# A WKV recurrence inside a two-layer decoder: empty-state columns in the scans, sums accumulated on TensorE, biases on ScalarE, and the two samples run one behind the other

**Profiler page.** The page is one execution under the profiler, slowest core; times in us unless marked ns, Lnnn a source line. Parts: engine busy times, 40 slices in busy tenths (PEclk is TensorE's granted clock), DMA queues, the critical chain, the costliest instruction groups (busy, mean ns, idle before and its releaser), DMA issues. The chain is left out here.

```text
span 494.4 us, 6450 instructions; the slowest of 8 cores (492.0 to 494.4 us)
## 1 busy us (share of the span) xinstructions
PE 375.1 (76%) x2320; PEld 226.5 (46%) x2320; DVE 267.4 (54%) x565; ACT 174.7 (35%) x472; POOL 116.0 (23%) x188
## 2 busy tenths in 40 slices
PE   4789798989699999999985899994297981003564
PEld 2458575756245444444442666652196640002231
DVE  0133324242368575577542337766817539997864
ACT  2312222223047566556541465511116602202430
POOL 1101111112124332424421133333510005521001
PEclk9879799999999999999998799989588986555959
DMA  8993000000099900000000983413900000000001
GB/s 204 240 370 134 1 1 0 1 0 1 0 297 300 322 40 2 1 0 1 1 0 5 302 310 98 131 30 90 309 11 2 1 0 0 1 0 0 0 1 42
DMA packets 7718, 40.20 MB, mean 81 GB/s; under 512 B 1844, under 2 KB 2632, under 8 KB 4808
## 3 DMA queue, kind: packets, MB, share of 16 engines
q1 hardware_dynamic: 7688, 39.79, 26.2%
HBM read 39.26 MB, written 0.53 MB: 80 GB/s over the span
## 5 line engine op out<-in xcount | busy, mean ns | idle before, releaser
L781 POOL TENSOR_SCALAR px<-px,xinv 128x512 f32<-128x512 f32 x64 | 43.1, 691 | 75.2 <-DVE xinv L702 75.2
L697 DVE TENSOR_REDUCE xmax<-xs 128x1 f32<-128x512 f32 x64 | 41.0, 683 | 26.9 <-PE xs L589 26.9
L647 ACT ACTIVATE px<-xs,xmax 128x512 f32<-128x512 f32 x64 | 43.6, 687 | 32.1 <-DVE xmax L697 32.1
L597 PEld LDWEIGHTS xt<-identf,px 128*128 128x128 f32 x256 | 28.5, 141 | 21.4 <-issue 19.4
L597 PE MATMUL xt<-identf,px 128*128 128x128 f32 x256 | 34.2, 275 | 3.8 <-ACT pT L641 3.4
L457 POOL TENSOR_SCALAR pa<-pa,ainv 128x128 f32<-128x128 f32 x32 | 11.3, 372 | 90.4 <-DVE ainv L434 90.4
L589 PE MATMUL xs<-kx,qx 64*128 64x512 f32 x128 | 31.8, 615 | 0.7 <-ACT qx L657 0.7
L612 PE MATMUL xo<-pT,vx 128*64 128x512 f32 x128 | 30.8, 604 | 0.9 <-DVE x L727 0.9
L271 PE MATMUL y<-wo,oaT 128*128 128x512 f32 x64 | 29.0, 596 | 0.8 <-DVE oaT L438 0.8
L361 ACT ACTIVATE pa<-pa,amax 128x128 f32<-128x128 f32 x32 | 12.4, 390 | 46.7 <-DVE amax L430 46.7
L1416 PE MATMUL bank<-identf,kT_no 128*128 128x128 f32 x8 | 2.2, 435 | 33.5 <-DVE kT_no L1772 33.5
(11 more groups left out here) (311 smaller groups left out, 816.5 us busy)
## 6 DMA issues: line engine op xcount, KB each, us to landing
d<-dram_d_in SPq DMA_DIRECT2D x2, 4096.0 KB, 29.0
w_rows<-dram_w_in SPq DMA_DIRECT2D x8, 1024.0 KB, 6.6
wo<-dram_wo_in SPq DMA_DIRECT2D x1, 4096.0 KB, 32.2
wk<-dram_wk_in SPq DMA_DIRECT2D x2, 1024.0 KB, 13.1
wv<-dram_wv_in SPq DMA_DIRECT2D x2, 1024.0 KB, 16.7
wq<-dram_wq_in SPq DMA_DIRECT2D x1, 1536.0 KB, 12.6
rows<-dram_rows_in SPq DMA_DIRECT2D x1, 1280.0 KB, 27.8
early_square<-dram_agg_in SPq DMA_DIRECT2D x1, 1024.0 KB, 5.6
```

Source lines behind the costliest of these rows:

```text
L597: mm = pe.transpose(xt[e].t[:, m * 128:(m + 1) * 128], px[:, t % 4, e, m * 128:(m + 1) * 128], ident[:])
L647: act.activation(px[:, t % 4, e, :], bank.t[:], ACT.Exp, bias=xmax[:, t % 4, e:e + 1], accum_out=xsum[:, t % 4, e:e + 1]).then_inc(bank.dr ...
L697: dve.tensor_reduce(xmax[:, t % 4, e:e + 1], bank.t[:], X, ALU.max, negate=True).then_inc(x_max[e], 1)
L781: pool.tensor_scalar(tile, tile, xinv[:, t % 4, e:e + 1], 1.0, ALU.mult, ALU.mult).then_inc(x_norm[e], 1)
```

**Timings so far.**

- Time, median of 3 runs: 499.31 us (499.28 to 500.78)
- The profiled execution: time / span of its slowest core: 496.33 us / 494.4 us
- Spans of the 8 cores: 492.0 to 494.4 us
- PE busy: 375.1 us, 76%
- DVE busy: 267.4 us, 54%
- ACT busy: 174.7 us, 35%
- POOL busy: 116.0 us, 23%

**Task.**

```python
x = _layernorm(x + _L1_attn_ref(x, ...))                              # "norm4"
x = _layernorm(x + _L1_xattn_ref(16, 128, 512, w, u, x, ctx_2048))    # the recurrence, "norm5"
x = _layernorm(x + _L1_ffn_ref(x, w1, w2))                            # quantised feed-forward, "norm6"

def _wkv(w, u, k, v):          # k = x, v = ctx_2048; per feature, along the tokens
    def step(carry, kv_t):
        p, q, o = carry
        kt, vt = kv_t
        no = jnp.maximum(o, u + kt)
        A = jnp.exp(o - no)
        E = jnp.exp(u + kt - no)
        y = (A * p + E * vt) / (A * q + E)
        no2 = jnp.maximum(w + o, kt)
        A2 = jnp.exp(w + o - no2)
        E2 = jnp.exp(kt - no2)
        return ((A2 * p + E2 * vt, A2 * q + E2, no2), y)
    # p = q = 0 and o = -1e38 before the first token

def _L1_ffn_ref(x, w1, w2):    # bitlinear: activations rounded to 8-bit steps by the row's largest value
    h = new_gelu(bitlinear(x, w1))      # 512 -> 2048
    return bitlinear(h, w2)             # 2048 -> 512
```

**Patch.** The chunks get a column of their own for the empty state: `kk`, `vv`, `on`, `pn`, `qn` and `decay` are 4 x 129 columns wide, column 0 of each chunk holding the very negative value or zero, so the tables `reset` and `wreset` fall away and the scans run over 516 columns. ScalarE adds the bonus `u` as a per-partition bias while it drains the bank (`running`), and the decay `w` as a bias of the exponential, both in four pieces of 128 columns. With `d = uk - o`, the two factors of the output are exp(-relu(d)) and exp(-relu(-d)), so the maximum `no` falls away. The two sums `A*q + E` and `A*p + E*v` are no longer added by VectorE or GpSimd: TensorE turns both summands and accumulates them in one bank each (`turned_sum`), and VectorE takes the reciprocal and the quotient from there, with tokens on the rows. GpSimd keeps only small operations in the recurrence. From "states" on the order of the parts is a new one, with sample 1 behind sample 0 on every engine.

```diff
@@ -1290,10 +1290,12 @@
 
 
 PARTS = ("gate mix mixed_norm norm3 queries keys1 scores weights values turned heads output norm4 keys running exponents "
-         "differences states quotient recurrent norm5 up largest down norm6").split()
+         "differences states quotient norm5 up largest down norm6").split()
 ORDER = [(part, b) for part in PARTS[:PARTS.index("queries")] for b in range(B)]
 ORDER += [("queries", 0), ("keys1", 0), ("queries", 1), ("scores", 0), ("keys1", 1), ("scores", 1), ("weights", 0), ("weights", 1)]
-ORDER += [(part, b) for part in PARTS[PARTS.index("values"):] for b in range(B)]
+ORDER += [(part, b) for part in PARTS[PARTS.index("values"):PARTS.index("states")] for b in range(B)]
+ORDER += [("states", 0), ("quotient", 0), ("states", 1), ("norm5", 0), ("quotient", 1)]
+ORDER += [("up", 0), ("norm5", 1), ("largest", 0), ("up", 1), ("down", 0), ("largest", 1), ("norm6", 0), ("down", 1), ("norm6", 1)]
 
 
 def take_turns(program):
...
-        wreset = sb("wreset", [128, NC, T])
-        reset = sb("reset", [128, NC, T])
+        T1 = T + 1
+        decay = sb("decay", [128, NC, T1])
...
-        kk_ = each_sb("kk", [128, D])
+        kk_ = each_sb("kk", [128, NC, T1])
...
-        v1 = each_sb("v1", [128, D])
+        v1 = each_sb("v1", [128, NC * T1])
...
-        vv = each_sb("vv", [128, D])
-        on, pn, qn = (each_sb(n, [128, D + 1]) for n in ("on", "pn", "qn"))
-        p_h = each_sb("p_h", [128, 4 * D])
+        vv, on, pn, qn = (each_sb(n, [128, NC, T1]) for n in ("vv", "on", "pn", "qn"))
+        p_h = each_sb("p_h", [128, 2 * D + 2 * NC * T1])
...
+        def flat(tile):
+            return tile[:].rearrange("p c t -> p (c t)")
+
+        def current(tile):
+            return tile[:, :, 1:T1]
+
+        def previous(tile):
+            return tile[:, :, 0:T]
+
+        def kept_and_new(b):
+
+            return [p_h[b][:, 2 * D + n * NC * T1:2 * D + (n + 1) * NC * T1].rearrange("p (c t) -> p c t", c=NC) for n in range(2)]
+
+        def past_and_now(b):
+
+            return [of_hidden(p_h[b], n) for n in range(2)]
+
+        def of_chunk(ap, c):
+            return ap[:, c * T:(c + 1) * T]
...
-                yield "quotient"
-                pe.wait_ge(done.sem, done.at(0, "y"))
-                turn(k1, "wkv", kT_no[b][:])
+                yield "states"
+                def turned_sum(bank, use, parts):
+
+                    pe.wait_ge(bank.drained, bank.empty(0, use))
+                    for n, (sem, value, tile) in enumerate(parts):
+                        pe.wait_ge(sem, value)
+                        for m in range(NC):
+                            cols = slice(m * 128, (m + 1) * 128)
+                            mm = pe.matmul(bank.t[:, cols], tile[:, cols], ident[:], start=(n + m == 0), stop=(n == 1),
+                                           skip_group_check=True)
+                    mm.then_inc(bank.filled, 1)
+
+                turned_sum(k2, "den", ((scalar_did.sem, scalar_did.at(0, "now"), past_and_now(b)[1]),
+                                       (done.sem, done.at(0, "aq"), kT_no[b])))
+                turned_sum(k1, "num", ((done.sem, done.at(0, "ev"), x3T_uk[b]), (done.sem, done.at(0, "ap"), qT_before[b])))
                 yield "norm5"
                 pe.wait_ge(done.sem, done.at(0, "bound"))
                 turn(k2, "xq", xq[b][:])
@@ -1534,7 +1567,8 @@
 
                 act.activation(tg[:, b, :], tg[:, b, :], ACT.Tanh, scale=0.5).then_inc(*mine.did("tanh"))
                 yield "mixed_norm"
-                drain(k2, "vT", vv[b][:])
+                act.wait_ge(k2.filled, k2.full(0, "vT"))
+                act.activation(current(vv[b]), chunks(k2.t[:]), ACT.Copy).then_inc(k2.drained, 1)
                 yield "norm3"
                 drain(k3, "x3T", x3T_uk[b][:])
                 yield "weights"
@@ -1552,13 +1586,30 @@
                 yield "heads"
                 drain(k1, "inv", heads[b][:])
                 yield "keys"
-                drain(k0, "kT", kk_[b][:])
+                act.wait_ge(k0.filled, k0.full(0, "kT"))
+                if b == 0:
+                    act.wait_ge(set_up, 1)
+                act.activation(current(kk_[b]), chunks(k0.t[:]), ACT.Copy).then_inc(*mine.did("kk"))
+                yield "running"
+                for c in range(NC):
+                    op = act.activation(of_chunk(x3T_uk[b][:], c), of_chunk(k0.t[:], c), ACT.Identity, bias=wu[:, c:c + 1])
+                op.then_inc(k0.drained, 1)
                 yield "exponents"
-                act.wait_ge(done.sem, done.at(0, "a2"))
-                act.activation(p_h[b][:, 2 * D:4 * D], p_h[b][:, 2 * D:4 * D], ACT.Exp).then_inc(*mine.did("expn"))
+                kept, new = kept_and_new(b)
+                act.wait_ge(done.sem, done.at(0, "zero"))
+                act.wait_ge(done.sem, done.at(0, "s"))
+                for c in range(NC):
+                    op = act.activation(kept[:, c, 1:T1], of_chunk(qT_before[b][:], c), ACT.Exp, bias=ww[:, c:c + 1])
+                op.then_inc(*mine.did("a2"))
+                act.wait_ge(done.sem, done.at(0, "e2"))
+                act.activation(current(new), chunks(heads[b][:]), ACT.Exp).then_inc(*mine.did("e2"))
                 yield "differences"
-                act.wait_ge(done.sem, done.at(0, "e"))
-                act.activation(p_h[b][:, 0:2 * D], p_h[b][:, 0:2 * D], ACT.Exp).then_inc(*mine.did("expo"))
+                past, now = past_and_now(b)
+                act.wait_ge(done.sem, done.at(0, "d"))
+                act.activation(past, kT_no[b][:], ACT.Relu)
+                act.activation(now, kT_no[b][:], ACT.Relu, scale=-1.0).then_inc(*mine.did("relu"))
+                act.wait_ge(mine.sem, mine.at(0, "relu"))
+                act.activation(p_h[b][:, 0:2 * D], p_h[b][:, 0:2 * D], ACT.Exp, scale=-1.0).then_inc(*mine.did("now"))
                 yield "norm5"
                 drain(k2, "xq", xqT[b][:])
                 yield "up"
@@ -1573,26 +1624,20 @@
 
         @block.gpsimd
         def _(pool):
-            cst = Steps(ctx, nc, "constants_gpsimd", "power reset z r resets")
+            cst = Steps(ctx, nc, "constants_gpsimd", "power")
             pool.memset(power[:], -0.5).then_inc(*cst.did("power"))
-            pool.memset(reset[:], 0.0).then_inc(*cst.did("reset"))
-            for b in range(B):
-                for tile in (on, pn, qn):
-                    mm = pool.memset(tile[b][:, 0:1], 0.0)
-            mm.then_inc(*cst.did("z"))
             pool.tensor_copy(of_head[:], ident[0:H1, 0:H1].rearrange("p (h o) -> p h o", o=1).to_broadcast([H1, H1, D1]))\
                 .then_inc(heads_table, 1)
-            pool.wait_ge(cst.sem, cst.at(0, "z"))
-            pool.memset(reset[:, :, 0:1], NEVER).then_inc(*cst.did("r"))
-            def decay_table():
-
-                pool.wait_ge(cst.sem, cst.at(0, "r"))
-                pool.tensor_tensor(wreset[:], reset[:], per_feature(ww), ALU.add).then_inc(*cst.did("resets"))
-                pool.wait_ge(cst.sem, cst.at(0, "resets"))
-                pool.sem_inc(set_up, 1)
+
+            def tables():
+
+                for b in range(B):
+                    pool.memset(vv[b][:, :, 0:1], 0.0)
+                    pool.memset(kk_[b][:, :, 0:1], NEVER)
+                pool.memset(decay[:, :, 0:1], NEVER)
+                pool.tensor_copy(current(decay), per_feature(ww)).then_inc(set_up, 1)
 
             def sample(b):
-                k0 = banks[b][0]
                 done, mine = vector[b], gpsimd[b]
 
                 def deviation(n, eps):
@@ -1609,26 +1654,10 @@
                 pool.wait_ge(done.sem, done.at(0, "x3"))
                 pool.tensor_tensor(base[b][:], res[b][:], bo, ALU.add).then_inc(*mine.did("x3b"))
                 if b == B - 1:
-                    decay_table()
+                    tables()
                 yield "output"
                 deviation("4", 1e-5)
-                yield "keys"
-                pool.wait_ge(k0.drained, k0.read(0, "kT"))
-                pool.tensor_tensor(chunks(x3T_uk[b][:]), chunks(kk_[b][:]), per_feature(wu), ALU.add).then_inc(*mine.did("uk"))
-                yield "running"
-
-                pool.wait_ge(done.sem, done.at(0, "on"))
-                pool.tensor_tensor(qT_before[b][:], on[b][:, 0:D], reset[:].rearrange("p c t -> p (c t)"), ALU.add)\
-                    .then_inc(*mine.did("before"))
-                yield "states"
-                pool.wait_ge(scalar[b].sem, scalar[b].at(0, "expo"))
-                pool.tensor_tensor(x3T_uk[b][:], of_hidden(p_h[b], 1), vv[b][:], ALU.mult).then_inc(*mine.did("ev"))
                 yield "quotient"
-                pool.wait_ge(done.sem, done.at(0, "q"))
-                pool.tensor_tensor(kk_[b][:], of_hidden(p_h[b], 0), qn[b][:, 0:D], ALU.mult).then_inc(*mine.did("aq"))
-                pool.wait_ge(mine.sem, mine.at(0, "aq"))
```

(77 more changed lines are left out.)

**Outcome.** New time over old: 0.9857, so faster.

| | before | changed kernel |
|---|---|---|
| Time, median | 499.29 us | 492.24 us (491.75 to 492.3) |
| Ratio, 95% interval | | 0.9857 (0.9826 to 0.9887) |
| Profiled execution: time / span of its slowest core | 496.33 / 494.4 us | 492.25 / 490.4 us |
| DVE busy | 267.4 us | 255.9 us |
| POOL busy | 116.0 us | 98.5 us |

In some executions of a kernel the cores of one die or of both show a lower granted clock and need more time; they are left out of every time and ratio given here, and the kernel of the last experiment had two of them (537 us) among its four.

A forecast was written before the change was run, and what follows sets the result against it. The last 85 us were taken as a VectorE chain, then VectorE alternating with two TensorE blocks. Recurrence -3.1 us plus staggering +0.8 us gave -2.3 us: 497.0 us, range 492.5 to 501.0 us.

The forecast's parts named there:

- The scans stay: VectorE's recurrence: the three scans per sample, like the 3342 ns reciprocal and the moments, were to remain as before.
- The stretched plain passes come down to 0.69 us: VectorE's recurrence: stretched passes, such as the 1162 ns mean, fall to the plain 692 ns without large GpSimd work beside them.
- Two passes of eleven go, and the recurrence gains 3.1 us: VectorE's recurrence: two full passes per sample removed, 2.8 us in all; with stretched ones shortened, 38.1 us becomes 35 us.
- the wait for ScalarE's longer chain: Recurrence: VectorE waits about 1 us for ScalarE's biased pieces, two relus and exponential, on top of 34 us.
- Staggering gives less than it seems to, +0.8 us: After the last moments: 44.6 us against 43.8 us before, though most of sample 0's "up" block is hidden.
- a block's slow start: TensorE block of 32: begins at half clock, 10 instructions in 3 us at 0.50, ends at full clock.
- this place: VectorE's queue: it stands in front of "down" of sample 0 before it may reduce sample 1; no separate size.
- It could end on the other side if bursts stay at half clock and ScalarE holds up a scan: Rival: 16 matmuls take 6.8 us, not 5.4, in two places; second scan 2 to 3 us late; 501.5 us; slower 0.20.

The follow-up runs named there:

- the last experiment: Changed kernel with "down" of sample 0 moved behind "largest" of sample 1 in VectorE's order alone; two executions took 485.52 and 484.76 us.

**Why the forecast had the direction but a third of the size.**

**Main cause.** The changed kernel is 7.05 us faster (499.29 to 492.24 us) because no large GpSimd pass runs beside VectorE's recurrence any more, and because VectorE has fewer passes there. With ten GpSimd passes of 128x512 that nothing depends on put back into the changed kernel, it took 499.2 us, the time of the kernel before. With the ten GpSimd passes of the kernel before moved to VectorE, it took 496.65 us, although VectorE had 6.9 us more to do. From the fourth norm to the last, in us per core (the medians of eight cores, from each kernel's trace), the steps are: 82.1 before; 79.1 with the GpSimd passes moved to VectorE; 72.6 with the new recurrence (seven VectorE passes per sample fewer than the step before: nine instead of sixteen); 75.8 with the staggered order on top, which is the changed kernel. The stage is 6.3 us shorter; the other 0.7 us of the 7.05 us were not traced to anything. The step to the new recurrence was not taken apart: it also adds ScalarE's biased pieces, the sums on TensorE and a wait of 1.6 us.

**"The scans stay": wrong, and the largest miss.** The forecast took the scans of the kernel before, 2.05 and 2.22 us, for the operation's own length, and gave each sample 6.4 us for three. Alone a scan takes 1.20 to 1.23 us, in the old tiles as in the new: 3.7 us for three. For both samples that is 5.4 us that the sum left out. By itself this would have given -7.7 us; that this lies close to the 7.05 us measured is in part luck, as the price of the staggered order was missed by 1.9 us the other way (below). The trace of before had shown it: the same scan took 1.23 us for one sample and 2.17 us for the other. A mean over two such values hides it.

**"The stretched plain passes come down to 0.69 us": right.** They did, and for the same reason. The step that failed is that the stretch was looked for in the plain passes alone. What is stretched is an operation with two inputs in SBUF, a scan as well; the reciprocal, with one input, took 3.34 us with a GpSimd pass beside it in the kernel before and 3.35 us without one in the changed kernel. The Trainium skill, "SBUF — State Buffer", section "Who interferes with whom", says that a VectorE instruction with two SBUF inputs contends with a GpSimd instruction that reads SBUF, and that one with at most one SBUF input outside the 2-port modes does not; its section "SBUF: two separate sides" adds that whichever starts first holds the shared ports for the whole instruction and the other stands still. By that rule each of these operations can be late by up to the length of a GpSimd pass: the trace agrees, the first pass, which began 0.03 us ahead of a scan, took 1.04 us and the scans beside passes came out 0.7 to 1.0 us longer.

**"Two passes of eleven go, and the recurrence gains 3.1 us": the count is right, the stage is not.** Nine passes per sample are left. From the first scan to the second sample's moments the kernel before took 38.1 us. The changed one takes 29.2 us for the same work (444.3 - 412.3 - 2.8 us, without the fifth norm of sample 0 that now stands in between), and the forecast had 35 us. Of the 5.8 us between forecast and measurement 5.4 us are the scans. The rest is small and goes both ways: the wait for ScalarE's longer chain, forecast at about 1 us, was 1.6 us, and a pass that waits for nothing follows the one before it after about 0.61 us, not 0.69.

**"Staggering gives less than it seems to, +0.8 us": the right sign, too small.** Against the kernel with the old order and the new recurrence (489.63 us) the staggered one takes 2.6 us more, and 3.3 us more in the stage. From the last moments of the fifth norm to the end of the last VectorE operation, with sample 0's share of that norm counted in, the changed kernel needs 46.5 us; the forecast had 44.6 and the kernel before 43.8. So the forecast of -3.1 + 0.8 = -2.3 us, put right in these two terms, is -2.3 - 5.8 + 1.9 = -6.2 us, against 6.3 us in the stage. The single blocks of 16 matmuls took 6.1 us each where 5.4 us was assumed: the granted clock was 0.50 (1.2 GHz) from 457 to 461 us in the one, and 0.50 and then 0.65 on average from 476 to 484 us around the other. That is 1.4 us of the 1.9 us that the forecast missed here. (The ten instructions that it read as a block's slow start include the small turns ahead of the block; its 3.6 us for sixteen at full clock were right, 3.62 us.) The half clock is not what makes the staggered order a loss. That is one place in VectorE's queue: VectorE takes "down" of sample 0 ahead of the quantisation of sample 1, stands there for 2.7 us (464.2 to 466.9 us), and then does 2.5 us of work, while the last TensorE block waits for that quantisation. With this part alone moved behind it in VectorE's order, the stage fell from 75.4 to 69.3 us and the time from 493.1 to about 485 us, below the 489.63 us of the old order, and a block of 16 at half clock was still in it. The forecast had named this place, but had not asked what another sequence could do.

**"It could end on the other side if bursts stay at half clock and ScalarE holds up a scan": partly seen, small.** This was the rival in which TensorE's short blocks take 6.8 us each and ScalarE delays a scan by 2 to 3 us, 501.5 us in all. Both effects exist: the two blocks took 6.1 us each, 1.4 us over the forecast in all, and VectorE waited 1.6 us for ScalarE behind the first `q` scan of sample 0. Both are outweighed.

**What to carry to other kernels.**

Before taking an operation's duration from a trace, look at its shortest and longest instances, and at what GpSimd does beside the long ones: here a mean of 2.1 us was 1.2 us of work and 0.9 us of standing in GpSimd's way. A GpSimd pass over SBUF data beside VectorE's two-input operations is not free help; here ten passes taken off VectorE at 0.69 us each had cost it about 1.0 us each. And when two samples are staggered, order each engine's queue by what the last block waits for: one part in the wrong place in VectorE's queue cost 6 us, about twice what the old, unstaggered order would have saved.

**What the runs showed of the hardware that was not expected.**

A scan over 516 columns of 128 partitions takes 1.23 us alone, less than twice a plain pass of 0.69 us; the 3.35 us reciprocal is as long as nearly three scans, whether it reads SBUF or PSUM.

The moment at which a core enters the last stage differs by up to 6 us between cores and executions (its first `kk` drain starts between 406.2 and 412.4 us in the seven profiles), although the code up to there is nearly the same in all of them and the stage behind it varies by at most 1.2 us within a profile. In the block of matmuls right ahead of it, the granted clock on the slowest core was 0.89 from 400 to 404 us in the kernel before and 0.50 in the changed kernel. Which core is late changes from one execution to the next, and the time of the execution follows it: in one of 494.98 us of the kernel before the mean clocks of all cores were 0.874 to 0.877, in those of 499.5 us and more the slowest core had 0.858 or 0.859. What decides which core gets less was not looked into.
